# Two conditional layers on one core: PE turns the identity over itself in three pauses of the start

## The chip, the core and the metric

The kernel runs on one core of a Trainium2 chip. Its engines are TensorE (PE), which multiplies matrices and turns 128x128 blocks, VectorE (DVE), ScalarE (ACT), GpSimd (POOL) and SyncE (SP), which here issues all DMAs. The metric is the device time of one execution, in microseconds (us); lower is better.

## The reference

Two layers are applied to x, 32 samples of 128 x 2048 in f32. Cut to what is computed:

```python
# layer 0, per sample b: its session's weights, exact gelu, two matrix products
xm  = x * (channel < channel_counts[b])
h   = gelu(einsum('bct,bch->bht', xm, W_sess[ids]) + b_sess[ids], approximate=False)
x   = x + (einsum('bht,hs->bst', h, W2) + b2) * (t < seq_lens[b])
# layer 1: a dense 2048 x 2048 product, and low-rank experts, two of eight per row
base   = einsum('btd,od->bto', x, W)
logits = einsum('btd,ed->bte', x, Wr) + 5 * one_hot(ids)
gates  = softmax over the top two logits, zero elsewhere
x      = x + base + 2 * einsum('bter,bte,eor->bto', einsum('btd,erd->bter', x, A), gates, B)
```

## The kernel before

The 32 samples go through in 8 groups of 4. A sample of a group has 4 pieces of 512 columns, so a group has 16 *quads*, the unit of layer 0. For a quad `q` PE does `hidden` twice (two halves of the 256 hidden rows, three matmuls each, as every f32 product is done as three products of rounded parts: L1265, L1266, L1267), ACT applies gelu (L783), ACT and DVE split the result into a head and a rest (`act_hi`: L791 on ACT, L1005 on DVE; `act_lo`: L920 on DVE), PE does `layer0_out` (six matmuls), ACT adds the bias (`delta`, L798), and DVE masks (L1021) and adds to the rows (L928). Then the quad is turned: PE transposes four 128x128 blocks (`turn_quad`, L1310) against the identity `ident`, and DVE (`copy_turned`, L1059) or ACT copies the result to `x1t`.

Layer 1 is a list of *tiles*: a tile is two products of three matmuls each (one per pair of samples), of a 128-row `left` slice, made of `x1t` by ACT's cast (L832) and DVE's rest (L920), with a `right` piece of the weights. Tiles write the four PSUM banks `main_ps`. Weights arrive as `raw` (L619), are split by ACT (L812) and DVE (L920), and in the first group are also stored for later groups; a `raw` slot is loaded anew when DVE has made its rest. In the first group DVE adds the identity to some pieces of `raw` beforehand (L1029).

Each engine's program is a fixed list, written out by hand; semaphores join them. PE's list begins with the first `START_QUADS` = 4 quads of the first group: `hidden` of quad 0, then `hidden` of quad 1 and `layer0_out` of quad 0, and so on, with `layer0_out` one quad behind; then `turn_quad(0, 1)`, the first tile, `layer0_out` of the fourth quad, the second tile and `hidden` of the fifth. From there `body(g)` interleaves tiles and quads. `ident` is one of the first instructions of DVE (L1204), which counts `table_step` up when it is written. `main_ps[3]` is first written by the first product that goes to it.

Of the kernel before, what the change touches and what calls it, by code (L numbers as in the profile page):

```python
# [12 lines left out]
P = 128  # L13
# [142 lines left out]
def pe_turning_step(q):  # L156

    if q < START_QUADS:
        return q - 1
    n = EARLY_STEPS[q] + 10  # L160
    while any(n - 1 <= step + 6 <= n + 1 for step in EARLY_STEPS.values()):
        n += 1
    return n
# [12 lines left out]
def build(nc, x, ids, channels, lengths, sess, w2, b2, side_t, w4, bt, out):  # L176
    ctx = ExitStack()
    with ctx:
        def sb(name, shape, dt=F32):
            return ctx.enter_context(nc.sbuf_tensor(name, shape, dt))  # L180

        def sem(name):
            return ctx.enter_context(nc.semaphore(name))
# [29 lines left out]
        ident = sb("ident", [P, P])  # L213
# [23 lines left out]
        main_ps = [ctx.enter_context(nc.psum_tensor(f"main_ps{b}", [P, CHUNK], F32)) for b in range(GROUP)]  # L237
# [20 lines left out]
        table_step = sem("table_step")  # L258
# [50 lines left out]
        def known(g, value):  # L309
            return g == value  # L310
# [4 lines left out]
        def tiles(g):  # L315
            return FIRST_TILES if known(g, 0) else TILES
# [4 lines left out]
        def slices(g):  # L321
            return FIRST_SLICES if known(g, 0) else SLICES
# [4 lines left out]
        def slice_no(g, m):  # L327
            return m if known(g, 0) else len(FIRST_SLICES) + len(SLICES) * (g - 1) + m

        def is_split(g, n):  # L330
            return is_split_tile(g, n)
# [8 lines left out]
        def split_no(g, n):  # L340
            return split_numbers[g, n]
# [8 lines left out]
        def slot_of(g, n):  # L350
            return tile_no(g, n) % W_SLOTS
# [28 lines left out]
        def bank(t, j):  # L380
            return main_ps[2 * j + t]

        def ends(g):
            return FIRST_ENDS if known(g, 0) else ENDS
# [4 lines left out]
        def last_tile_of(g, stage, j):  # L389

            return max(n for n, entry in enumerate(tiles(g)) if entry[8] == stage and entry[5] == j)

        def last_tile_of_slice(g, m):
            starts = [start for _, _, start in slices(g)] + [n_tiles(g)]
            return max(n for n in range(starts[m], starts[m + 1]) if tiles(g)[n][0] != "gated")
# [43 lines left out]
        def has_spare(g, q):  # L439
            return QUADS * g + q < LAST_SPARE  # L440
# [90 lines left out]
        def quad_no(g, q):  # L531
            return QUADS * g + q

        def place_of(g, q):

            return (q % 2, q // 2) if known(g, 0) and q < FIRST_QUADS else (q // CHUNKS, q % CHUNKS)
# [7 lines left out]
        def piece_of(g, q):  # L544
            c, t = place_of(g, q)
            return row_of(g, c)[:, t * CHUNK:(t + 1) * CHUNK]
# [715 lines left out]
        def _(pe):  # L1262
            def product(out_, left_hi, left_lo, right_hi, right_lo, start, stop, resumed=False):

                nc.tensor.matmul(out_, left_hi, right_hi, start=start, stop=False, skip_group_check=resumed)  # L1265
                nc.tensor.matmul(out_, left_hi, right_lo, start=False, stop=False, skip_group_check=resumed)  # L1266
                return nc.tensor.matmul(out_, left_lo, right_hi, start=False, stop=stop, skip_group_check=resumed)  # L1267

            def hidden(g, q, h, bank):

                number, c = quad_no(g, q), place_of(g, q)[0]
                if h == 0:
                    if known(g, 0) and q < 2:
                        pe.wait_ge(sess_ready, q + 1)
                    elif q % CHUNKS == 0 and not (known(g, 0) and q < FIRST_QUADS):
                        pe.wait_ge(sess_ready, GROUP * g + c + 1)
                    pe.wait_ge(x_lo_ready, number + 1)
                    if not (known(g, 0) and q < 1):
                        pe.wait_ge(act_ready, HALVES * number)
                elif not has_spare(g, q):  # L1280
                    pe.wait_ge(delta_ready, number)
                at = slice(h * P, (h + 1) * P)
                product(bank[:], sess_hi[:, c % 2, at], sess_lo[:, c % 2, at], x_hi[:, q % 2, :],
                        x_lo[:, q % 2, :], True, True).then_inc(hidden_ready, 1)
# [17 lines left out]
            def turn_quad(g, q, bank):  # L1302
                number = QUADS * g + q
                if number >= START_QUADS - 1:
                    pe.wait_ge(x1t_ready, number)
                    pe.wait_ge(delta_ready, max([START_QUADS - 1] + [i for i in EARLY_STEPS if i < LAST_SPARE and
                                                                     EARLY_STEPS[i] + 6 < pe_turning_step(number)]) + 1)
                pe.wait_ge(x1_ready, number + 1)
                for a in range(CHUNK // P):
                    turned = nc.tensor.transpose(bank[:, a * P:(a + 1) * P], piece_of(g, q)[:, a * P:(a + 1) * P],  # L1310
                                                 ident[:])
                turned.then_inc(quad_turned, 1)

            def left_of(g, n, t):

                name, k = tiles(g)[n][0], tiles(g)[n][4]
                if name == "gated":
                    return gated_t[:, 0, t], gated_t[:, 1, t]
                m = sum(start <= n for _, _, start in slices(g)) - 1
                at = slice(k % 2 * P, k % 2 * P + P)  # L1320
                return left[:, m % X_SLOTS, 0, t, at], left[:, m % X_SLOTS, 1, t, at]
# [30 lines left out]
            def tile(g, n):  # L1352
                name, half, source, _, k, j, side_tile, starts, _ = tiles(g)[n]
                if known(g, 0) and n == 2:
                    pe.wait_ge(x1t_ready, START_QUADS - 1)
                is_end = any(last_tile_of(g, end, j) == n for end, *_ in ends(g))
                for m, (_, _, start) in enumerate(slices(g)):
                    if start == n:
                        pe.wait_ge(left_ready, slice_no(g, m) + 1)
                if side_tile is not None and j == 1:  # L1360
                    side_products(g, n, k)
                if name == "gated":
                    pe.wait_ge(gated_lo_ready, 2 * g + half + 1)
                if is_split(g, n):
                    pe.wait_ge(w_lo_ready, split_no(g, n) + 1)
                else:
                    pe.wait_ge(right_loaded[slot_of(g, n)], DMA * right_load_counts[g, n])
                begun = max(i for i in range(n + 1) if tiles(g)[i][5] == j and tiles(g)[i][7])
                resumed = any(begun <= last_tile_of(g, end, j) < n for end, *_ in ends(g))
                for t in range(PAIR):  # L1370
                    wait_read(g, n, t, j)
                    last = product(bank(t, j)[:], *left_of(g, n, t), right[:, slot_of(g, n), 0],
                                   right[:, slot_of(g, n), 1],
                                   starts, is_end, resumed)
                    if t == 0 and is_end:
                        last.then_inc(main_ready, 1)
                last.then_inc(w_used, 1)

            def wait_read(g, n, t, j):

                mine = [i for i, entry in enumerate(tiles(g)) if entry[5] == j and i < n]
                if not mine:
                    if not known(g, 0):
                        before = 0 if known(g, 1) else 2
                        wait_evicted(pe, g - 1, len(ends(before)) - 1, t, j)
                    return
                for i, (end, *_) in enumerate(ends(g)):
                    if last_tile_of(g, end, j) == mine[-1]:
                        wait_evicted(pe, g, i, t, j)
# [7 lines left out]
            def body(g, begin=0):  # L1397
                for n in range(begin, n_tiles(g)):
# [7 lines left out]
                    for half, end in enumerate(side_ends(g)):  # L1406
                        if n == end + 9:
                            turn_gated(g, half)

            for q in range(START_QUADS):  # L1410
                for h in range(HALVES):
                    hidden(0, q, h, layer0_ps[h])
                if q == 1:
                    pe.wait_ge(w2_ready, 1)
                if q == START_QUADS - 1:
                    turn_quad(0, 0, main_ps[0])
                if q > 0:
                    layer0_out(0, q - 1, spare_ps)
            turn_quad(0, 1, main_ps[1])
            tile(0, 0)  # L1420
            layer0_out(0, START_QUADS - 1, spare_ps)
            tile(0, 1)
# [45 lines left out]
```

## Time and profile before

| | before |
|---|---|
| runs shown, median (lowest to highest) | 1903.6 us (1902.2 to 1904.27) |
| profiled execution | 1908.08 us, span 1906.3 us |
| PE busy | 1859.7 us, 98% of the span |
| DVE busy | 1571.2 us, 82% |
| ACT busy | 997.4 us, 52% |
| mean granted TensorE clock | 0.995 |

The span is the time from the first to the last instruction of one profiled execution. Busy time is the time in which at least one instruction of the engine runs. The granted clock is the share of TensorE's full rate in a stretch; 1.00 is the upper level (2.4 GHz), 0.50 the lower one (1.2 GHz). The profile has no record of it ahead of 15.8 us, and shows 1.00 there. A view by instructions gives for each row its start, its duration, the engine, the line, the operation, what is written and read, and in brackets how long its engine stood idle before it and what ended that.

### The profile page before, as it was taken

Reading aid. Unit: us, or ns where it says so; the run is one execution under the profiler, and the core shown is the slowest. Engines: PE = TensorE matmul, PEld = TensorE weight load, DVE = VectorE, ACT = ScalarE, POOL = GpSimd, SP = SyncE. Lnnn points to the kernel's source line nnn. Section 1 sums busy time; section 2 is a strip of 40 time slices with the busy share of each in tenths; the row PEclk is TensorE's granted clock in tenths of the full one; section 3 lists DMA queues with packets and bytes.
Section 4 is the critical chain, followed back from the end, with each engine's and each line's share of the span. In section 5 each row is a group of like instructions: output and inputs, shape, how many; then the busy total and the mean of one; then the engine's idle time right before and its main releaser. Section 6 shows DMA issues by size and latency. Waiting matters only on the chain. (4 is left out here: it accounts for less than half of the span.)

```text
span 1906.3 us, 26328 instructions
## 1 busy us (share of the span) xinstructions
PE 1859.7 (98%) x8592; PEld 1531.3 (80%) x8592; DVE 1571.2 (82%) x3065; ACT 997.4 (52%) x1741; POOL 0.9 (0%) x6
## 2 busy tenths in 40 slices
PE   6999999999999999999999999999999999999998
PEld 4787787887878888788888888888888888888887
DVE  6899777899899888889789897898888888887534
ACT  5666465656654555445554455545554455543332
POOL 0000000000000000000000000000000000000000
PEclk8999999999999999999999999999999999999999
DMA  6898978878788678676677776786767867868886
GB/s 209 280 321 304 351 276 289 299 235 300 245 308 324 211 240 284 234 266 222 229 277 257 260 227 225 267 295 221 241 233 241 296 211 239 284 213 273 271 284 239
DMA packets 174216, 499.57 MB, mean 262 GB/s; under 512 B 19842, under 2 KB 24066, under 8 KB 165890
## 3 DMA queue, kind: packets, MB, share of 16 engines
q1 hardware_dynamic: 174082, 497.91, 76.8%
q8 instruction: 69, 1.13, 0.2%
q14 instruction: 65, 0.53, 0.1%
HBM read 415.52 MB, written 82.31 MB: 261 GB/s over the span
## 5 line engine op out<-in xcount | busy, mean ns | idle before, releaser
L1265 PE MATMUL main_ps<-right,left 128*128 128x512 f32 x1824 | 731.8, 401 | 15.6 <-DMA right<-right_kept 7.1
L1267 PE MATMUL main_ps<-right,left 128*128 128x512 f32 x1824 | 715.4, 392 | 0.0
L1266 PE MATMUL main_ps<-right,left 128*128 128x512 f32 x1824 | 713.5, 391 | 0.0
L812 ACT CAST right<-raw 128x512 fp32r<-128x512 f32 x584 | 358.3, 620 | 402.8 <-PE main_ps L1267 343.3
L920 DVE TENSOR_TENSOR right<-raw,right 128x512 fp32r<-128x512 f32 x584 | 397.0, 686 | 141.0 <-ACT right L812 139.6
L1265 PEld LDWEIGHTS main_ps<-right,left 128*128 128x128 f32 x1824 | 343.6, 188 | 82.9 <-DMA right<-right_kept 8.8
L1267 PEld LDWEIGHTS main_ps<-right,left 128*128 128x128 f32 x1824 | 343.2, 188 | 76.2
L1266 PEld LDWEIGHTS main_ps<-right,left 128*128 128x128 f32 x1824 | 344.6, 189 | 64.1
L1051 DVE STREAM_TRANSPOSE x1t<-rows 32x256 f32<-32x256 f32 x800 | 348.6, 436 | 12.9
L920 DVE TENSOR_TENSOR act_lo<-act,act_hi 128x512 fp32r<-128x512 f32 x256 | 175.5, 687 | 70.8 <-ACT act_hi L791 66.6
L783 ACT ACTIVATE act<-layer_ps,sess_raw 128x512 f32<-128x512 f32 x256 | 175.8, 687 | 51.0 <-PE layer_ps L1267 49.7
L798 ACT ACTIVATE delta<-layer_ps,b_col 128x512 f32<-128x512 f32 x98 | 67.4, 688 | 257.6 <-PE layer_ps L1267 257.5
L1021 DVE SCALAR_TENSOR_TENSOR masked<-iota,length_left,delta 128x512 f32<-128x512 f32 x128 | 95.8, 749 | 75.5 <-ACT delta L798 75.1
L791 ACT CAST act_hi<-act 128x512 fp32r<-128x512 f32 x226 | 140.4, 621 | 31.1 <-PE spare_ps L1267 11.0
L1265 PE MATMUL layer_ps<-x_hi,sess_hi 128*128 128x512 f32 x256 | 102.6, 401 | 12.3 <-DVE x_lo L920 10.2
L1068 DVE TENSOR_TENSOR acc<-acc,main_ps 128x512 f32<-128x512 f32 x156 | 99.5, 679 | 3.6 <-PE main_ps L1267 3.4
L1266 PE MATMUL layer_ps<-x_lo,sess_hi 128*128 128x512 f32 x256 | 102.1, 399 | 0.0
L1267 PE MATMUL layer_ps<-x_hi,sess_lo 128*128 128x512 f32 x256 | 101.8, 398 | 0.0
L920 DVE TENSOR_TENSOR left<-x1t,left 128x512 fp32r<-128x512 f32 x144 | 98.4, 683 | 0.7 <-ACT left L832 0.7
L832 ACT CAST left<-x1t 128x512 fp32r<-128x512 f32 x144 | 88.9, 618 | 4.3 <-DVE x1t L1059 4.3
L928 DVE TENSOR_TENSOR rows<-rows,masked 128x512 f32<-128x512 f32 x124 | 85.1, 686 | 1.4
L776 ACT CAST x_hi<-rows 128x512 fp32r<-128x512 f32 x124 | 76.8, 619 | 16.3 <-DMA rows<-x 16.3
(101 smaller groups left out, 1913.0 us busy)
## 6 DMA issues: line engine op xcount, KB each, us to landing
right<-right_kept SPq DMA_DIRECT2D x392, 512.0 KB, 4.7
raw<-w SPq DMA_DIRECT2D x288, 256.0 KB, 5.0
raw<-right_sums SPq DMA_DIRECT2D x256, 256.0 KB, 4.4
out<-acc SPq DMA_DIRECT2D x64, 512.0 KB, 7.3
right_kept<-right SPq DMA_DIRECT2D x60, 512.0 KB, 4.2
rows<-x SPq DMA_DIRECT2D x29, 1024.0 KB, 7.4
sums<-w SPq DMA_DIRECT2D x16, 1024.0 KB, 6.7
right_sums<-sums SPq DMA_DIRECT2D x16, 1024.0 KB, 6.9
```

Of the source, the lines that this page charges most:

```text
L783: nc.scalar.activation(act[:, h, :], bank[:], ACT.Gelu, bias=sess_raw[:, place_of(g, q)[0] % 2, HID + h:HID + h + 1]).then_inc(act_ready, 1)
L791: nc.scalar.copy(act_hi[:, h, :], act[:, h, :]).then_inc(act_hi_ready[h], 1)
L812: nc.scalar.copy(right[:, slot_of(g, n), 0], raw[:, raw_slot(g, n)]).then_inc(w_hi_ready, 1)
L832: nc.scalar.copy(left[:, m % X_SLOTS, 0], quarter_of(name, pair)).then_inc(left_hi_ready, 1)
L920: return nc.vector.tensor_tensor(out_, whole, head.bitcast(F32), ALU.subtract)
L928: nc.vector.tensor_tensor(piece_of(g, q), piece_of(g, q), masked[:], ALU.add).then_inc(x1_ready, 1)
L1021: nc.vector.scalar_tensor_tensor(out=masked[:], in0=iota[:], scalar=left_, in1=delta[:], op0=ALU.is_lt, op1=ALU.mult).then_inc(masked_read ...
L1051: turned = nc.vector.transpose(to[:, :, i * BLOCK:(i + 1) * BLOCK], source[:, :, j:j + BLOCK])
L1068: nc.vector.tensor_tensor(to, to, bank(t, j)[:], ALU.add).then_inc(ve_evicted, 1)
L1265: nc.tensor.matmul(out_, left_hi, right_hi, start=start, stop=False, skip_group_check=resumed)
L1266: nc.tensor.matmul(out_, left_hi, right_lo, start=False, stop=False, skip_group_check=resumed)
L1267: return nc.tensor.matmul(out_, left_lo, right_hi, start=False, stop=stop, skip_group_check=resumed)
```

## The change

On PE's list three runs of transposes are added. Each turns the identity over itself into the first 128 columns of `main_ps[3]`, and nobody reads the result. Twenty-four stand ahead of the first quad, behind a wait until the identity is written; four behind `hidden` of the first quad; forty behind `turn_quad(0, 1)`, ahead of the first tile of the second layer. Nothing else differs.

```diff
+            def keep_busy(times):
+
+                for _ in range(times):
+                    nc.tensor.transpose(main_ps[3][:, 0:P], ident[:], ident[:])
+
+            pe.wait_ge(table_step, 1)
+            keep_busy(24)
             for q in range(START_QUADS):
                 for h in range(HALVES):
                     hidden(0, q, h, layer0_ps[h])
+                if q == 0:
+                    keep_busy(4)
                 if q == 1:
                     pe.wait_ge(w2_ready, 1)
                 if q == START_QUADS - 1:
...
             turn_quad(0, 1, main_ps[1])
+            keep_busy(40)
             tile(0, 0)
             layer0_out(0, START_QUADS - 1, spare_ps)
             tile(0, 1)
```

## Rows read from the trace of the kernel before

**Rows 1.** The page's top: span; busy us, share and instructions.

```profile
span 1906.3 us, 26328 instructions
...
PE 1859.7 (98%) x8592; PEld 1531.3 (80%) x8592; DVE 1571.2 (82%) x3065; ACT 997.4 (52%) x1741; POOL 0.9 (0%) x6
```

**Rows 2.** By stage: stretch, length, PE, PEld, DVE, ACT, POOL; clock, DMA share, GB/s.

```profile
25.40:29.30 3.90, 0.17 (x2) 0.00 (x0) 3.87 (x8) 0.00 (x0) 0.00 (x0) 1.00 0.78 207
29.30:31.00 1.70, 0.00 (x0) 0.00 (x0) 0.97 (x2) 1.16 (x2) 0.00 (x0) 0.56 0.81 257
31.00:36.00 5.00, 4.99 (x12) 3.92 (x13) 0.00 (x0) 0.00 (x0) 0.00 (x0) 0.50 0.30 125
36.00:40.00 4.00, 3.67 (x18) 2.78 (x16) 2.37 (x4) 2.76 (x5) 0.00 (x0) 0.96 0.00 0
40.00:43.10 3.10, 1.77 (x9) 1.50 (x10) 3.07 (x8) 2.38 (x5) 0.00 (x0) 1.00 0.01 3
43.10:46.50 3.40, 3.40 (x14) 2.96 (x14) 3.40 (x7) 3.13 (x6) 0.00 (x0) 0.51 0.93 228
46.50:60.00 13.50, 13.50 (x65) 11.26 (x64) 8.99 (x19) 6.72 (x12) 0.00 (x0) 1.00 0.87 313
```

**Rows 3.** PE in order of time, first, second and fourth quad.

```profile
7.68 0.77 PE L1265 MATMUL layer_ps<-x_hi,sess_hi 128*128 128x512 f32 x1 [7.68 <-DVE x_lo L920]
...
9.95 0.63 PE L1267 MATMUL layer_ps<-x_hi,sess_lo 128*128 128x512 f32 x1
11.45 0.76 PE L1265 MATMUL layer_ps<-x_hi,sess_hi 128*128 128x512 f32 x1 [0.87 <-ACT act L783]
...
16.08 0.40 PE L1267 MATMUL spare_ps<-act_hi,w_lo 128*128 128x512 f32 x1
...
20.06 0.47 PE L1265 MATMUL layer_ps<-x_hi,sess_hi 128*128 128x512 f32 x1 [0.35 <-ACT act L783]
...
21.30 0.39 PE L1267 MATMUL layer_ps<-x_hi,sess_lo 128*128 128x512 f32 x1
```

**Rows 4.** ACT's and DVE's timeline, and DVE's busy time in one stretch.

```profile
10.62 0.69 ACT L783 ACTIVATE act<-layer_ps,sess_raw 128x512 f32<-128x512 f32 x1 [0.59 <-PE layer_ps L1267]
...
16.58 0.43 DVE L1005 CAST act_hi<-act 128x512 fp32r<-128x512 f32 x1 [2.15 <-PE spare_ps L1267]
...
17.24 1.29 DVE L920 TENSOR_TENSOR act_lo<-act,act_hi 128x512 fp32r<-128x512 f32 x2 [0.23 <-ACT act_hi L791]
...
17.24:29.58 12.34, 12.24 (x21) 1.00 0.91 327
```

**Rows 5.** Line 619 in 7.8 to 8.25: the first weight piece's load.

```profile
L619 SPq DMA_DIRECT2D raw<-w x1: 432/432/432, 7.9 to 7.9; - x1
...
DMA to landing us min/median/max: 5.7/5.7/5.7
```

**Rows 6.** Identity, transposes (last row: line 1310, ns min/median/max), first tile.

```profile
1.52 0.29 DVE L1204 TENSOR_SCALAR ident<-iota,part 128x128 f32<-128x128 f32 x1 [1.52 <-POOL part L763]
...
21.53 0.60 PE L1310 MATMUL main_ps<-ident,rows 128*128 128x128 f32 x4
...
24.91 0.65 PE L1310 MATMUL main_ps<-ident,rows 128*128 128x128 f32 x4 [0.86 <-DVE rows L928]
31.01 0.79 PE L1265 MATMUL main_ps<-right,left 128*128 128x512 f32 x1 [5.45 <-DVE left L920]
...
44.00 1.05 PE L1310 MATMUL spare_ps<-ident,rows 128*128 128x128 f32 x4
...
L1310 PE MATMUL spare_ps<-ident,rows x84: 270/272/421, 44.0 to 329.1; 128*128 128x128 f32 x84
```

**Rows 7.** DVE and SP in order of time, behind the first tile.

```profile
37.23 0.75 DVE L1021 SCALAR_TENSOR_TENSOR masked<-iota,length_left,delta 128x512 f32<-128x512 f32 x1 [6.27 <-ACT delta L798]
...
42.09 0.93 SPq L619 DMA_DIRECT2D raw<-w x2
```

**Rows 8.** What PE waited for behind 47 us: sum, times, longest.

```profile
PE main_ps L1265 <- DMA right<-right_kept: 7.1, 5, 3.0
```

## The prediction

> **What bounds the kernel now.** I read the top of the page first: PE is busy 1859.7 of the 1906.3 us [rows 1], so whatever PE loses counts, unless another engine would have made it wait anyway. Then I read the table by stage of the first 60 us, for the granted clock, because the change adds nothing but work for PE that nobody reads. Its column for the clock says 0.56 in 29.3 to 31.0, 0.50 in 31.0 to 36.0, 0.51 in 43.1 to 46.5 and 1.00 from there to 60 [rows 2]: 0.50 is the lower of TensorE's two levels, 1.2 GHz, 1.00 the upper, 2.4 GHz. The 0.56 puts the fall at 29.5, after PE had done nothing since 25.6 [rows 6], and the 0.96 of 36.0 to 40.0 the rise at 36.3; the fall at 43.1 came after a stretch of 3.1 us in which it worked 1.77. Third, PE's own rows. Six matmuls of the first quad take from 7.68 to 10.58, that is 2.90 us; six of the same kind at 20.06 take until 21.69, 1.63 us [rows 3]. So PE is at the lower level in the first quads too, though the clock column has no record there. It is at the upper one by 16.08, where a matmul lasts 0.40 instead of 0.63 us [rows 3]. Last, DVE and ACT, which decide what becomes of PE time saved here.
>
> PE waits for three things before 43 us that matter here: 7.68 us for its first operands, 0.87 us for ACT's second gelu at 11.45, and 5.45 us for the first tile's left operand at 31.01 [rows 3, 6]. The change fills these three.
>
> **The change, part by part.** It removes nothing and moves nothing. It adds 68 transposes of 128x128 on PE, each with its weight load, and one wait, on the identity, which DVE has made at 1.81 [rows 6]. Behind that wait on PE stands only the first quad, which can't start before 7.68.
>
> *What a transpose costs.* Four in a row take 0.60 us at the upper level and 1.05 at the lower, and the last of them 0.27 and 0.42 [rows 6]; so one follows the other in (0.60-0.27)/3 = 0.11 us, and in 0.21 us at the lower level.
>
> *The twenty-four, ahead of the first quad.* From about 1.9 us at the lower level: 24 x 0.21 = 5.0, end at 7.0 to 7.2. The first operands come at 7.68, so they lie wholly inside a wait, with 0.5 us to spare; if the clock rises on the way they end sooner. Cost 0. What they can give is the upper level in the first quads. Step by step: the six matmuls end 2.90-1.63 = 1.27 us sooner. ACT's second gelu, which waited 0.59 us for the sixth at 10.62 [rows 4], starts at 9.35 and the second quad on PE at 11.45-1.27 = 10.18. From there twelve matmuls run in order to the first layer's first output, now from 11.45 to 16.48, 5.03 us [rows 3]. At the upper level they need about 1.63+1.4 = 3.0, so it comes at 13.2, 3.3 us sooner. DVE waited 2.15 us for just that, until 16.58 [rows 4]. What is late next is a load: the identity has to be added to the first weight piece, issued at 7.85 and landed 5.7 us later, at 13.6 [rows 5], and the add stands ahead on DVE (0.2 us). So DVE's cast starts at 13.9, 2.7 us sooner. The wait of 0.23 us behind it [rows 4], for ACT, goes as well, since ACT had its own go at 13.2: 3.0 us. From 17.24 to 29.58 DVE is busy 12.24 of 12.34 us [rows 4]; nothing else holds that row of work up, so its end, the cast behind it and the first tile at 31.01 come 3.0 us sooner. **Term one: -3.0 us.** Bounds: -3.3 if the load is in earlier, 0 if the clock doesn't rise.
>
> *The four, behind the first quad.* 4 x 0.21 = 0.85 us at the lower level, from 10.4, end by 11.3, ahead of the 11.45 at which the wait ends; 0.45 us at the upper one. Cost 0, covered by the wait for gelu. They serve to leave no pause in the first quads; what they give is in term one.
>
> *The forty, ahead of the first tile.* PE's last transposes of the quad end at about 25.4 (24.91 with 0.65 us) [rows 6]. At the upper level forty take 40 x 0.11 = 4.3 us, end at 29.7, and PE stands idle 1.3 us instead of 5.45. All of this moves 3.0 us to the left with term one. Cost 0 as long as they stay at the upper level; the price otherwise is with the rivals. What they can give: the tile's and the last quad's twelve matmuls, from 31.01 on, at the upper level. The lower one holds from 31.0 until about 36.3 [rows 2], and twelve matmuls at 2.90/6 against 1.63/6 us save 2.5; I take 2.4, since the first one's start-up stays. ACT's and so DVE's next step hangs on the end of exactly these: DVE idled 6.27 us before its mask at 37.23 [rows 7]. From there the row runs over the residual, the copy and two rest steps to SP, whose next load went out only at 42.09 [rows 7], with the DMA queues at a share of 0.00 in 36.0 to 40.0 and 0.01 in 40.0 to 43.1 [rows 2]. No load of these 10 us is late, so loads, too, start 2.4 us sooner. **Term two: -2.4 us.** Bounds: -2.65 (half of 5.3 us) and +2.8, below.
>
> *The second fall, 43.1 to 46.5.* The two waits that stood ahead of it (1.77 us of work in 3.1) stay, so I count it unchanged. If it vanished PE would gain half of 3.4, 1.7 us; that widens the range downwards only.
>
> Sum: -3.0 - 2.4 = -5.4 us. The profiled execution took 1908.1 us around its span of 1906.3, so it would take 1902.7; the runs have a median of 1903.6, 4.5 us below the profiled one, and from that I get **1898.2 us**. It holds if the shift at 42 us carries to the end: PE is without a wait in 46.5 to 60 [rows 2], and the waits behind that (the longest sum is 7.1 us for right_kept loads [rows 8]) are for loads that are themselves issued after DVE's and PE's steps, which shift along.
>
> Do transposes count as work for the clock? Row by row: four of them stand at 44.00, in the unbroken work ahead of the rise at 46.5 [rows 2, 6], and four at 24.91 to 25.56, after which the upper level stayed until 29.5. So they don't stand in the way, but neither place has transposes alone. The Trainium skill, "TensorE: Matmul & The Clock Gate", Part 4 (PE-mode transpose), says that the upper level isn't engaged for transpose mode, which is not counted as PE work in the same way. By that rule both terms would be 0; by the rows I lean the other way, and no row here settles it. It is rival two.
>
> **Rivals.** *One: transposes hold the clock but don't raise it by themselves.* For: they sit only among matmuls before a rise [rows 2, 6]. The twenty-four then give nothing; the four still close the pause of 0.87 us, and PE works without a break from 7.68, so the rise, now ahead of 16.08 and behind a break that ended at 11.45, comes sooner: at best by the 11.45-7.68 = 3.8 us by which the work without a break begins sooner, worth half of it, 1.9 us, at worst not at all; I take -1.5. The forty are followed by 1.3 us of idleness, and whether the upper level outlasts it is open: 0 to -2.4, I take -1.2. Together -2.7: 1900.9 us.
>
> *Two: they don't count at all.* Then the clock falls in the third pause as now, at 29.5, by which 37 of the forty are done; the other three take 0.6 and end at 30.1, before 31.01. Nothing changes: 1903.6 us.
>
> *Three: slower.* As two, but the clock falls sooner. With the fall x us after 25.4 the forty end at 25.4 + x + 2(4.3 - x) = 34.0 - x, later than 31.01 once x is below 3.0. At x = 0 they run 40 x 0.21 = 8.4 us, and the first tile is 2.8 us late, at the lower level as now: 1906.4 us. Against it: the profile has the fall at x = 4.1. A start of the twenty-four later than 2.5 us would add to it.
>
> *Four: the gain is swallowed.* PE waits some 30 us in the rest of the kernel (1906.3 less 1859.7 is 46.6, less the 14 us of the three waits). If what is late there doesn't shift, PE's lead is lost in them: about 1902. Against: the idle DMA queues ahead of 42.09.
>
> **How the numbers follow.** Forecast, both terms: 0.50, own range 1896.5 to 1900.3 (1.7 us below for a second fall that vanishes, 2.1 above for a first quad still partly at the lower level). Rival one 0.24, two 0.13, three 0.06, four 0.07. The range 1896.5 to 1904.4 takes in rivals one, two and four and leaves out three and the tails. A measurement of this kernel tells about 0.2%, 3.8 us, from no change; that line lies at 1899.8 and 1907.4. Faster beyond it: 0.86 of the forecast and 0.2 of rival one, 0.48. Slower beyond it: tail of rival three, 0.04. Within it: 0.48.
>
> **What the profile after would show.** Right: the first quad's matmuls 0.23 us apart, DVE's first cast of the second quad's activations at about 13.9, the first tile at about 28.0 with matmuls of 0.40 us, SP's next load at about 36.7. Wrong: matmuls 0.43 us apart at 7.68 (term one); a granted clock of 0.50 at the first tile or transposes 0.21 us apart among the forty (term two); the first tile later than the left operand that it waits for (rival three); a PE idle sum behind 60 us that is larger by what was gained (rival four).

## The result, and the profile after

The changed kernel takes **1896.3 us** (median of 7 runs, 1894.4 to 1898.4), the kernel before, run beside it, 1903.6 us (7 runs, 1900.9 to 1906.4). The ratio is 0.9961, 95% interval 0.9951 to 0.9971: 7.3 us faster, with 5.5 to 9.3 in the interval. The forecast was 1898.2 and its range began at 1896.5, so the gain was under-forecast by 1.9 us, and the measured median lies 0.24 us below the range. The profiled execution took 1894.41 us.

PE of the changed kernel, in order of time (start, duration, engine, line, operation, tiles and shape; in brackets the idle time before and what ended it):

```profile
1.86 4.69 PE L1413 MATMUL main_ps<-ident 128*128 128x128 f32 x24 [1.86 <-DVE ident L1204]
7.49 0.48 PE L1265 MATMUL layer_ps<-x_hi,sess_hi 128*128 128x512 f32 x1 [0.94 <-DVE x_lo L920]
...
8.73 0.40 PE L1267 MATMUL layer_ps<-x_hi,sess_lo 128*128 128x512 f32 x1
...
10.00 0.47 PE L1265 MATMUL layer_ps<-x_hi,sess_hi 128*128 128x512 f32 x1 [0.43 <-ACT act L783]
...
21.47 0.66 PE L1310 MATMUL main_ps<-ident,rows 128*128 128x128 f32 x4 [0.87 <-DVE rows L928]
21.96 4.53 PE L1413 MATMUL main_ps<-ident 128*128 128x128 f32 x40
27.57 0.50 PE L1265 MATMUL main_ps<-right,left 128*128 128x512 f32 x1 [1.08 <-DVE left L920]
27.91 0.40 PE L1266 MATMUL main_ps<-right,left 128*128 128x512 f32 x1
```

Against [rows 3, 6]: the first quad starts with its operands as before (7.49, it was 7.68), but its six matmuls follow each other in 0.23 instead of 0.43 us, and the second quad starts at 10.00 (11.45). The first tile starts at 27.57 (31.01), with matmuls of 0.40 us. PE waited 1.08 us for it.

DVE and SP of the changed kernel, in order of time:

```profile
13.23 0.29 DVE L1029 TENSOR_TENSOR raw<-raw,ident 128x128 f32<-128x128 f32 x1 [0.57 <-DMA raw<-w]
13.44 0.42 DVE L1005 CAST act_hi<-act 128x512 fp32r<-128x512 f32 x1
...
31.41 0.75 DVE L1021 SCALAR_TENSOR_TENSOR masked<-iota,length_left,delta 128x512 f32<-128x512 f32 x1 [3.90 <-ACT delta L798]
...
36.30 0.93 SPq L619 DMA_DIRECT2D raw<-w  x2
```

DVE's cast, at 16.58 in [rows 4], is at 13.44, right behind the add that waited for the weight load, as the prediction had it. The mask of [rows 7] moves from 37.23 to 31.41, SP's load from 42.09 to 36.30: 5.8 us. The table by stage (stretch, length, PE, PEld, DVE, ACT, POOL; clock, DMA share, GB/s):

```profile
22.50:28.00 5.50, 4.42 (x39) 4.13 (x38) 4.30 (x8) 1.17 (x2) 0.00 (x0) 1.00 1.04 409
28.00:33.00 5.00, 5.00 (x23) 4.04 (x22) 1.55 (x3) 2.31 (x5) 0.00 (x0) 1.00 0.29 120
33.00:37.00 4.00, 2.34 (x13) 1.73 (x12) 3.58 (x9) 2.53 (x5) 0.00 (x0) 0.93 0.00 0
37.00:40.00 3.00, 3.00 (x12) 2.41 (x11) 3.00 (x6) 2.43 (x5) 0.00 (x0) 0.53 0.87 197
40.00:46.50 6.50, 6.50 (x33) 5.38 (x32) 4.08 (x8) 3.13 (x6) 0.00 (x0) 1.00 0.97 360
```

The first fall of [rows 2] (0.56, then 0.50 until 36) is gone; the second is still there, 0.53 in 37 to 40 behind a stretch with 2.34 us of work in 4, where it was 43.1 to 46.5.

The two profiled executions differ by 13.7 us, not 7.3: 1908.08 lies 4.5 us above the median of its kernel. 5.8 of the 13.7 lie ahead of SP's load, 7.9 behind it. So the pair cannot say by itself how much of the median's gain comes from where; the experiments had to.

### The profile page after: what moved, and what is told of

Read it like the earlier page. It is cut to its first block and busy times, and to the rows that moved or that the text cites. A ratio compares the mean times of both kernels' runs of the same rounds, so it can differ in the third digit from the quotient of the medians.

```text
span 1892.6 us, 26464 instructions
## 1 busy us (share of the span) xinstructions
PE 1860.9 (98%) x8660; PEld 1536.1 (81%) x8660; DVE 1570.8 (83%) x3065; ACT 998.4 (53%) x1741; POOL 0.9 (0%) x6
## 5 line engine op out<-in xcount | busy, mean ns | idle before, releaser
L920 DVE TENSOR_TENSOR x_lo<-rows,x_hi 128x512 fp32r<-128x512 f32 x124 | 85.0, 686 | 0.2
```

The costliest lines, as they stand in the source:

```text
L920: return nc.vector.tensor_tensor(out_, whole, head.bitcast(F32), ALU.subtract)
```

## The experiments

Each kernel was timed beside the kernel before. "Difference" is that of the means, with its standard error; the place of SP's first load behind 30 us, the row at 42.09 in [rows 7], is from the profile of that run. The expectations weigh three theories. Theory one: the end gains what the start gains, one to one, and what two profiles differ by behind that is scatter. Theory two: an earlier start also takes waits away behind 60 us, so the end gains more than the start. Theory four (there is no third): 68 transposes with their weight loads are 136 more instructions in PE's list, which shifts all that hangs on how far PE is in that list. All kernels compute the whole.

### The kernel before once more

No edit.

> The kernel before, unchanged, for a second profile. Theory one (the gain is the shift made in the first 47 us, and what two profiles differ by behind that is scatter of waits and clock): time 1903.6 +-2 us, first tile between 29 and 31.7 us, and behind 100 us its matmuls stand up to several us away from those of the first profile of before, either way. Theory two (the shift itself takes waits away behind 60 us): behind 60 us this profile follows the first one of before within 1 us, and the one after stays 7 to 8 us further ahead than at 47 us.

Measured: 1903.8 against 1903.6 us, ratio 1.0001 [0.9992, 1.0009]. Its profile matters more. PE of this run, in order of time:

```profile
8.89 0.63 PE L1265 MATMUL layer_ps<-x_hi,sess_hi 128*128 128x512 f32 x1
...
11.24 0.47 PE L1265 MATMUL layer_ps<-x_hi,sess_hi 128*128 128x512 f32 x1 [0.87 <-ACT act L783]
11.55 0.39 PE L1266 MATMUL layer_ps<-x_lo,sess_hi 128*128 128x512 f32 x1
...
28.81 0.79 PE L1265 MATMUL main_ps<-right,left 128*128 128x512 f32 x1 [5.45 <-DVE left L920]
```

The same program comes to the upper level at the second quad (0.39 us at 11.55) and not only within the third block of six matmuls (0.63 at 12.87, 0.40 at 16.08 in the profile before). The first tile is 2.2 us earlier (28.81 against 31.01), and SP's load is at 40.21 instead of 42.09. So the start of the kernel before has two courses, 1.9 us apart, and the profile that the prediction was read from had the late one. The execution took 1900.4 us, 7.7 less than the other: 5.8 of them lie behind SP's load, so the rest of the kernel scatters too, and theory two's "within 1 us" there did not come.

### The first two parts without the forty

```diff
             turn_quad(0, 1, main_ps[1])
-            keep_busy(40)
             tile(0, 0)
```

> Only the twenty-four and the four, without the forty. Theory one: quads at the upper level, first tile at 27.6 to 28.0 us instead of 31.0, then its matmuls 0.43 us apart as before; -3.0 to -3.4 us, about 1900.4. Theory two: more than that, 4 to 5 us, the excess coming behind 60 us. If transposes worked only by filling the pause behind the first quad, the first quad's matmuls would stand 0.43 us apart and it would be -1.5.

Measured: 1898.5 us, ratio 0.9977 [0.9965, 0.9988], difference -4.6 ± 0.9, theory two's size rather than theory one's, though theory one lies within two standard errors. PE of this run:

```profile
27.57 0.79 PE L1265 MATMUL main_ps<-right,left 128*128 128x512 f32 x1 [5.45 <-DVE left L920]
28.16 0.63 PE L1266 MATMUL main_ps<-right,left 128*128 128x512 f32 x1
```

The first tile starts where it does after the whole change, but at the lower level (0.63): the clock has fallen in the 5.45 us of idleness. SP's load is at 38.80.

### The forty alone

```diff
-            pe.wait_ge(table_step, 1)
-            keep_busy(24)
...
-                if q == 0:
-                    keep_busy(4)
```

> Only the forty, ahead of the first tile. Theory one: first tile where it was before (29 to 31.7), twelve matmuls behind it 0.23 us apart, SP's load at about 42.1-2.4 = 39.7 us; -2.4 us, about 1901.2. Theory two: -3 to -4. If the forty did nothing alone: 1903.6.

Measured: 1900.4 us, ratio 0.9983 [0.9972, 0.9995], difference -3.3 ± 0.9. The first quads had the late course here (the tile at 30.78), and the tile ran at the upper level. SP's load is at 39.45, 2.6 us ahead of the late 42.09: term two by itself. The two halves measured apart, -4.6 and -3.3, add up to -7.9; the whole measured -7.2 ± 1.0 and, further below, -8.5 ± 0.9: they don't swallow each other.

### Eighty in place of forty

```diff
-            keep_busy(40)
+            keep_busy(80)
```

> All three, but eighty instead of forty ahead of the first tile: 80 x 0.11 = 8.6 us from 22.0 end at 30.6, so the first tile is 3.0 us later than after (30.6 instead of 27.6) and still at the upper level. It measures what a shift at the start is worth at the end. Theory one (one to one): 1896.3 + 3.0 = 1899.3. Theory two (waits behind 60 us follow the shift): +4 or more, over 1900. If a shift were partly swallowed by later waits: under 1898.

Measured: 1900.9 us, ratio 0.9988 [0.9979, 0.9996], difference -2.6 ± 0.4. PE of this run:

```profile
21.90 8.90 PE L1413 MATMUL main_ps<-ident 128*128 128x128 f32 x80
30.55 0.48 PE L1265 MATMUL main_ps<-right,left 128*128 128x512 f32 x1
```

The eighty outlast the wait, and the tile comes 3.0 us later than behind the forty, at the upper level. By means, the whole is 5.0 ± 0.6 us slower than with forty (1901.0 against 1896.0, the changed kernel's twelve runs). So lateness at this place is paid in full, and some 2 us on top, as SP's load is 2.9 us later (39.22): more than theory one has. In this run the clock stayed at the upper level through 40 to 46.5 us as well, and that bought nothing visible.

### The changed kernel once more

No edit to the changed kernel.

> The changed kernel, unchanged, on the same chip as the runs that follow. Theory one (gain = what SP's first load behind 30 us moves, one to one; the rest is scatter): SP's load at 36.2 to 36.6, from there to the end 1856 to 1859 us as in the five other profiles of this series, and a median nearer to 1898 than the first seven runs had. Theory two (the start gives more than it moves): median 1896.3 +-0.6 again, and from SP's load to the end shorter than in before by 2 us or more.

Measured: 1894.5 us, ratio 0.9951 [0.9938, 0.9965], difference -8.5 ± 0.9; SP's load at 36.28, as in the first profile (36.30). The gain is real, larger than the forecast's 5.4, and theory one's "nearer to 1898" missed. But theory two's shorter rest is not in the profiles either: from SP's load to the end of the span this one takes 1859.1 us, the kernel before's second one 1858.4. The start no longer has two courses in these profiles.

### The twenty-four alone

```diff
-                if q == 0:
-                    keep_busy(4)
...
-            keep_busy(40)
```

> Only the twenty-four. If transposes alone raise the clock: it rises while they run, ahead of 7.5 us, the first quad's matmuls stand 0.23 us apart, first tile at 27.6, about the time of the first two together (1899.0 mean), so the four bring under 0.5 us. If they only help in company of matmuls: first quad 0.43 us apart and about 1902.

Measured: 1898.4 us, ratio 0.9971 [0.9958, 0.9983], difference -5.4 ± 0.7. The first quad's matmuls stand 0.23 us apart, the first tile is at 28.14, SP's load at 39.04. The twenty-four do by themselves all that the end shows of the first two parts. The tile's 28.14 against 27.57 is not the lack of the four: DVE's add waited for the weight load until 13.82 here and until 13.02 with the four; in the last run below, which has the four, until 13.88, and the tile is at 28.39. It is the load that the prediction named as late next.

### The four alone

```diff
-            pe.wait_ge(table_step, 1)
-            keep_busy(24)
...
-            keep_busy(40)
```

> Only the four, in the pause behind the first quad. First quad at the lower level for certain. If filling the pause is what raises the clock sooner: the rise lies between 10.5 and 13 us instead of 15.8, first tile 1 to 2 us sooner than 30.8, -1 to -1.7 us (1902). If the four don't count: no difference, 1903.6.

Measured: 1902.9 us, ratio 0.9989 [0.9980, 0.9998], difference -1.7 ± 0.8. The tile is at 28.83 and SP's load at 40.27, which the kernel before reaches too, without the four (28.81 and 40.21). What the four do to the clock this run cannot tell.

### Transposes in the pauses ahead of the second fall as well

```diff
             turn_quad(0, 2, main_ps[2])
+            keep_busy(6)
             body(0, 2)
...
+                if known(g, 0) and n == 2:
+                    keep_busy(7)
```

(The second piece stands in `tile`, so that it acts in the third tile only.)

> All of the change, and thirteen transposes more: six behind the third turned quad and seven behind the side products, in the two waits (0.78 and 0.87 us) ahead of the second fall. If those waits make the fall: no 0.50 between 33 and 47 us, third to fourth tile 1.7 us shorter on PE. Theory one says that this brings nearly nothing at the end, since SP's load at 36.3 is issued before it and the loads set the pace from there: 0 to -0.5 us against after. If PE's time counts there: -1.7 us.

Measured: 1896.4 us, ratio 0.9958 [0.9944, 0.9971], difference -6.9 ± 1.0. The table by stage of this run:

```profile
33.00:36.00 3.00, 2.87 (x24) 2.50 (x23) 2.58 (x7) 1.61 (x5) 0.00 (x0) 1.00 0.00 0
36.00:40.00 4.00, 3.91 (x24) 3.20 (x22) 4.00 (x8) 3.91 (x9) 0.00 (x0) 1.00 0.62 146
```

The second fall is gone (1.00 in both) and the time is that of the changed kernel. SP's load is at 36.39, unmoved. So PE's time between 33 and 47 us does not bound the end; that the chain over DVE to SP's load does fits, as the end follows the load in the table below. The 1.7 us by which the prediction widened its range downwards "for a second fall that vanishes" were no gain to be had.

### 136 instructions that do nothing, in the kernel before

A wait on a count long reached; two of them make one PE instruction. 68 such instructions stand ahead of the first quad, 68 ahead of the first tile.

```diff
+            for _ in range(136):
+                pe.wait_ge(table_step, 1)
             for q in range(START_QUADS):
...
             turn_quad(0, 1, main_ps[1])
+            for _ in range(136):
+                pe.wait_ge(table_step, 1)
             tile(0, 0)
```

> The kernel before with 136 instructions more on PE's list, as many as the change adds (68 transposes and 68 weight loads), but ones that do nothing: waits on a semaphore that is long at its value, half ahead of the first quad, half ahead of the first tile, where PE stands idle. No clock, no engine is touched. PE's list is loaded from memory in blocks of 16 KB while it runs, so every later block is asked for 136 instructions sooner in the program. Theory one (only the start counts): 1903.6 +-1, first tile at 29 to 31.7, the stalls of about 1 us at the low-rank tiles behind 600 us as before. Theory four (where the block loads fall decides which row loads are late, and thereby those stalls): start as before, but no stall at 1480 us and a median of about 1901, 2 to 3 us less than before.

Measured: 1903.6 us, ratio 1.0001 [0.9992, 1.0010], difference +0.2 ± 0.7. But the instructions were not free:

```profile
9.28 0.77 PE L1265 MATMUL layer_ps<-x_hi,sess_hi 128*128 128x512 f32 x1 [9.28 <-DVE w_hi L1214]
...
32.20 0.76 PE L1265 MATMUL main_ps<-right,left 128*128 128x512 f32 x1 [7.03 <-issue]
```

From 1.81, when the identity is written, to 9.28 the 68 took 7.47 us, 0.11 each; the first quad was 1.6 to 1.8 us late, and SP's load at 42.83, 0.7 us behind the later course of the kernel before and 2.6 behind the earlier. The end was not late by that, so this run speaks for something gained elsewhere, but it mixes two effects.

### 48 of them

```diff
-            for _ in range(136):
+            for _ in range(48):
```

(at both places, against the last kernel)

> The same with 48 instructions, as many as the twenty-four transposes add. Theory one: 1903.6. Theory four: about 1901, since only_24 was 2 to 3 us better than the 2 us by which its first load moved; the start as before.

Measured: 1901.5 us, ratio 0.9995 [0.9987, 1.0004], difference -1.3 ± 0.6. The start is that of the kernel before in its earlier course (SP's load at 40.41). The interval holds 1: inconclusive.

### 136 of them, spread over waits

The instructions are hidden in time that PE waits anyway: 46 ahead of the first quad, 6 behind it, 46 ahead of the first tile, 6 in the third tile, 16 ahead of a tile near the end of the first group and 16 near the end of the second. `pad(n)` is n of them.

```diff
+                if known(g, 0) and n == 2:
+                    pad(6)
...
+                    if known(g, 0) and n == 117:
+                        pad(16)
                     tile(g, n)
+                    if known(g, 1) and n == 112:
+                        pad(16)
...
+            pad(46)
             for q in range(START_QUADS):
...
+                if q == 0:
+                    pad(6)
...
+            pad(46)
             tile(0, 0)
```

> The kernel before with 136 instructions more on PE's list that do nothing, as in pad136, but spread so that each lies inside a wait that PE has anyway (0.11 us each by pad136): 46 ahead of the first quad, 6 ahead of the second, 46 ahead of the first tile, 6 in the third tile, 16 each in the waits of 2 to 3 us at about 310 and 570 us. Starts as before: first quad at 7.5, first tile at 29 to 31.7. Theory one: 1903.5 +-0.7. Theory four: 2 us or more below, about 1901.3, with no stall at 1480.

Measured: 1902.3 us, ratio 0.9990 [0.9980, 1.0000], difference -1.6 ± 0.6. The page's top and PE of this run:

```profile
span 1899.3 us, 26464 instructions
...
PE 1856.1 (98%) x8592; PEld 1530.6 (81%) x8592; DVE 1570.6 (83%) x3065; ACT 997.9 (53%) x1741; POOL 0.9 (0%) x6
```

```profile
7.57 0.77 PE L1265 MATMUL layer_ps<-x_hi,sess_hi 128*128 128x512 f32 x1 [7.57 <-DVE x_lo L920]
...
29.12 0.76 PE L1265 MATMUL main_ps<-right,left 128*128 128x512 f32 x1 [5.64 <-DVE left L920]
```

It has the instruction count of the changed kernel (26464; 26328 before), no transpose more (x8592), and the start of the kernel before in its earlier course (29.12 and SP's load at 40.33; 28.81 and 40.21). So what it gained was not gained in the start, unless the runs beside it had the later course more often than its own. Of the seven profiles without the twenty-four, five have the earlier course and two the later; which one the runs without a profile had, nothing here tells.

### 58 more in the changed kernel

`pad(3)`, `pad(3)`, `pad(8)` and `pad(6)` in the four places of the start, behind the transposes where there are any, `pad(6)` in the third tile, and `pad(16)` twice as in the last kernel.

```diff
             keep_busy(24)
+            pad(3)
...
             keep_busy(40)
+            pad(8)
             tile(0, 0)
```

> The changed kernel with 58 such instructions more, again inside waits: first quad at 7.5, first tile at 27.6, SP's load at 36.3 as in after. Theory one: 1896.0 as after. Theory four: the blocks then lie 194 instructions off those of before, between fourth_pause (162) and third_80 (216), which both had 1 to 2 us more behind SP's load than after: 1897.5 to 1898.

Measured: 1897.7 us, ratio 0.9969 [0.9957, 0.9981], difference -6.5 ± 0.9, about 1.3 us more than the changed kernel. SP's load is at 37.01, 0.7 later than without them, which accounts for half. Inconclusive on the rest.

### All of them side by side

The shift of SP's load is taken from the kernel before's later course (42.09) and from its earlier one (40.21).

| kernel | SP's load, us | shift from 42.09 / 40.21 | difference at the end, us |
|---|---|---|---|
| whole change, second series | 36.28 | -5.8 / -3.9 | -8.5 ± 0.9 |
| whole change, first series | 36.30 | -5.8 / -3.9 | -7.2 ± 1.0 |
| with the second fall filled | 36.39 | -5.7 / -3.8 | -6.9 ± 1.0 |
| whole change and 58 | 37.01 | -5.1 / -3.2 | -6.5 ± 0.9 |
| 24 and 4 | 38.80 | -3.3 / -1.4 | -4.6 ± 0.9 |
| 24 | 39.04 | -3.1 / -1.2 | -5.4 ± 0.7 |
| 24, 4 and 80 | 39.22 | -2.9 / -1.0 | -2.6 ± 0.4 |
| 40 | 39.45 | -2.6 / -0.8 | -3.3 ± 0.9 |
| none, the kernel before once more | 40.21 | -1.9 / 0.0 | -0.2 ± 0.5 |
| 4 | 40.27 | -1.8 / +0.1 | -1.7 ± 0.8 |
| 136 hidden | 40.33 | -1.8 / +0.1 | -1.6 ± 0.6 |
| 48 | 40.41 | -1.7 / +0.2 | -1.3 ± 0.6 |
| 136 | 42.83 | +0.7 / +2.6 | +0.2 ± 0.7 |

The end follows the load, as the prediction said. It does so with an offset: measured from 40.21 every altered kernel gains 1.5 to 4.6 us more than its start. Part of that can be the mixture of courses in the kernel before (if its runs have both, its mean load lies between 40.21 and 42.09); for the changed kernel 1.4 and 2.7 us stay over even from 42.09.

Theory two's sizes fit several of these rows, but its cause does not fit the waits. PE's waits between 47 and 1880 us add up to 23.3 and 20.9 us in the two profiles of the kernel before, and to 18.6 and 20.3 in the two of the changed kernel. But in those with 48, 136 and 136 hidden, whose start is not earlier, they are 19.7, 19.6 and 20.1 too. An earlier start is not needed for fewer waits.

## Why the prediction was right and where it was wrong

**Term one (24 and 4), forecast -3.0.** The steps came as described: the rise during the twenty-four, 0.23 us in the first quad, the second quad at 10.00 (forecast 10.18), DVE's cast at 13.44 (13.9), the first tile at 27.57 (28.0), -3.4 against the profile before. The next late thing was the weight load, as named. (Its own steps, 2.7 and 0.23, add up to 2.9 rather than 3.0.) Its size at the end was -4.6 ± 0.9, or -5.4 ± 0.7 for the twenty-four alone. The "four" were given a role, that of leaving no pause, that no run shows they have: without them the second quad stands at 10.00 and at the upper level as well.

**Term two (40), forecast -2.4.** First tile at the upper level, DVE's wait ahead of its mask down from 6.27 to 3.90 us, SP's load at 36.30 and 36.28 (forecast 36.7), 2.5 us earlier than the 38.80 without the forty. At the end -3.3 ± 0.9 alone.

**The second fall** stayed, as counted. That its vanishing would be worth 1.7 us was wrong, as the run that filled it showed.

**Transposes and the clock.** The prediction left it open, at odds of 0.50 against 0.37 for rivals one and two. The rows decide. In the changed kernel nothing but transposes ran on PE from 1.86 on. Those of the twenty-four up to 4.5 us, and those behind 5.9 (duration in ns: lowest, median, highest):

```profile
L1413 PE MATMUL main_ps<-ident x13: 421/421/476, 1.9 to 4.5; 128*128 128x128 f32 x13
```

```profile
L1413 PE MATMUL main_ps<-ident x6: 272/272/273, 5.7 to 6.3; 128*128 128x128 f32 x6
```

The rise lies among them, and the first quad began at the upper level: so in all seven profiles with the twenty-four, and in none of the seven without. The 24 raised the clock and the 40 held it, and with that rivals one and two fall. The Trainium skill, "TensorE: Matmul & The Clock Gate", Part 4 (PE-mode transpose), has it that the upper level doesn't engage for transposes. The rows differ from it, and the measurement decides (the trace lists these transposes as MATMUL; whether the page's mode is set in them, it does not tell). Rival three's point, forty that outlast the wait, was reached only with eighty, where 3.0 us of lateness did cost, and more than that (5.0 ± 0.6 us). Rival four falls: the gain was not swallowed.

**The step that failed** is the carry: "It holds if the shift at 42 us carries to the end", which the sum takes one to one, together with a range that allowed a larger gain only from the second fall. The shift at SP's load was 5.8 us in the profile pair (forecast 5.4), but the end moved by 7.3 and 8.5 us in two series. In the terms of the sum it is the first that was too small: -3.0 with a bound of -3.3, against -4.6 ± 0.9 measured. The eighty say the same with the other sign, 2.9 us at SP's load and 5.0 ± 0.6 at the end. Two things were missing.

First, the base. The prediction saw that its profile was 4.5 us above the median and took this off as a constant. Part of the 4.5 stood in the very stretch that was read: the late course of the start, 1.9 us at SP's load. Against the earlier course the change is worth only 3.9 us there. So that the shift met the forecast was in part luck, as the forecast and the pair both rest on a late start. As a shift of the average start 5.4 was probably too large, and the rest of the gain then larger still than the 1.9 us by which the total missed.

Second, the rest of the kernel probably did not stay as it was. The 136 hidden instructions gained 1.6 ± 0.6 us with a start as in the kernel before, an interval that ends at no change (1.0000). The place where such a gain shows in the profiles is PE's last low-rank tile of a group. PE of the kernel before, at the first of two such places:

```profile
807.82 0.39 PE L1267 MATMUL main_ps<-right,gated_t 128*128 128x512 f32 x1
809.53 0.47 PE L1265 MATMUL main_ps<-right,gated_t 128*128 128x512 f32 x1 [1.32 <-issue]
```

What landed just then is a `right_kept` load, issued at 800.8 and landed 8.7 us later, that stands on the queue behind the 1 MB load of the next rows (L589, issued at 799.9, landed 8.2 us later). What the view of waits lists for PE in 700 to 1500 us (waited for: sum, times, longest), before and, in the second fence, after:

```profile
PE main_ps L1265 <- issue: 2.1, 2, 1.3
PE side_ps L1394 <- DVE gated L1116: 0.2, 1, 0.2
```

```profile
PE side_ps L1394 <- DVE gated L1116: 0.2, 1, 0.2
PE main_ps L1265 <- DVE gated_t L920: 0.2, 1, 0.2
```

So this pair has 2.1 us of such waits fewer after. The kernel before's own second profile shows how much of that is scatter:

```profile
PE main_ps L1265 <- issue: 0.7, 1, 0.7
```

The wait of 1.32 us at 809.5 is not in it (there the row load took 6.1 us). The second place is: 0.76 us at 1487.7 in the one profile, 0.72 at 1480.3 in the other. All the row loads (issued after 47 us), first before, then after:

```profile
DMA to landing us min/median/max: 5.7/7.4/13.7
```

```profile
DMA to landing us min/median/max: 5.5/6.7/13.5
```

The second profiles have medians of 7.1 and 6.9, so this difference is small too. Theory four gives a reason for the second place: PE's list is itself loaded over DMA, in packets of 16 KB (1.13 MB in 69) that the page counts in its queue section, and 136 instructions move these in time. That this queue is PE's is taken from the one packet that 136 instructions add. First before, then after:

```profile
q8 instruction: 69, 1.13, 0.2%
```

```profile
q8 instruction: 70, 1.15, 0.2%
```

In before one such packet (`q8 instruction: 1` in 1472 to 1478) comes ahead of the row load of 1478.7, which then took 7.6 us and made PE wait 0.76 us; after has none in 1455 to 1475, around the same load at 1466.1, which took 5.9. At this load the pattern holds in all fourteen profiles. In three, the kernel before twice and the four alone, a packet comes 3.3 or 3.4 us ahead; the load took 7.6 to 7.9 us and PE waited 0.72 to 0.98. In the eleven others none comes within 8 us ahead, and the load took 5.8 to 6.8.

Elsewhere it does not hold as a rule. Of six other such loads with a packet 3.2 to 3.4 us ahead, two took 7.7 and 8.4 us and four 6.4 or 6.5. The 8.4 is in the run with eighty, at 1017.7, and PE waited 1.50 us behind it, which may be most of what that run lost beyond its start. And others were late without a packet: the load at 799.9 above has no `q8` packet between 795 and 806. That the number of PE's instructions has an effect of its own is thus made likely, not shown, and by the hidden 136 it would be about 1.6 of the 7.3 to 8.5 us. Up to three us more, by which series and which course of the start is taken, stay open. Single profiles can't place them: from SP's load to the end of the span the fourteen take 1856.3 to 1864.2 us, the kernel before both 1864.2 and 1858.4, the changed kernel 1856.3 and 1859.1.

## What to carry to other kernels

Where PE waits for another engine and the granted clock falls in the wait, or has not yet risen, unread work that ends inside the wait gives the upper level to the first matmuls behind it; it pays where those matmuls' result is what the next engine and the next load wait for (here SP's load), and not where PE alone gets ahead. Size the filler from the wait: forty that end 1.1 us early gained, eighty cost 5.0 us against them. Before a start-up stretch is priced from one profile, look whether that profile's run lies at the median; if not, the deviation may stand in the stretch that is being read.

## What the runs showed of the hardware

- Transposes alone raised the clock: nothing else had run on PE when the twenty-four, which began at 1.86 us, sped up (0.42 us long each until 4.5 us, 0.27 from 5.7 on), and the first quad's matmuls were 0.40 us long at once. Eighty of them, 8.90 us, ran at 0.11 us each and left the upper level to the tile behind them.
- Without them the rise came at one of two places in the same program, at the second quad (0.39 us at 11.55) or within the third block of six matmuls (0.39 at 15.85), and the start differed by 1.9 us at SP's load.
- A wait that is already satisfied is not free on PE: 68 instructions of two waits each took 7.47 us ahead of the first quad and 7.03 ahead of the first tile, 0.11 and 0.10 each, about as much as a 128x128 transpose at the upper level.
